# Two-layer decoder on one core: the cross-attention loop with its K, V and maximum work in other slots

### What does this kernel compute?

```python
def _L0_xattn_ref(Q, K, V, ...):          # Q: normed x (16,56,128); K = V = ctx (16,1500,128); 16 heads of 8
    q = _split_heads(Q @ W_q.T + b_q)
    k = _split_heads(K @ W_k.T + b_k)
    v = _split_heads(V @ W_v.T + b_v)
    scores = jnp.einsum('bhqd,bhkd->bhqk', q, k) / jnp.sqrt(jnp.float32(D_K))
    probs = jax.nn.softmax(scores, axis=-1)
    ctx = jnp.einsum('bhqk,bhkd->bhqd', probs, v)
    return ctx.reshape(B, S, H * d) @ W_o.T + b_o
```

### Which lines change?

The three thirds of V (for b+1) go to slots 0, 3 and 6, the three of K (for b+2) to slots 1, 4 and 7, each at the end of its slot. They were in slots 1, 5, 9 and 3, 7, 11. The first scores of a slot are issued next to each other between scores and outputs; FIRST changes, so that slots 2, 5, 8 and 9 have three. The context of b+3 is fetched ahead of the second third of the K parts, and no longer ahead of the last. ScalarE copies V out of PSUM with one instruction a third (VectorE did it with four additions); the bias of V is added later, to the attention's output.

```diff
-FIRST = (2, 3, 2, 3, 2, 3, 2, 3, 2, 2, 0, 0)
+FIRST = (2, 2, 3, 2, 2, 3, 2, 2, 3, 3, 0, 0)
+V_AT, K_AT = (0, 3, 6), (1, 4, 7)
...
+        BV = sb("BV", [128, 1])
...
+                             (XWO[:, :], x_wo), (BV[:, 0:1], rows[0:1, R_BV:R_BV + D].rearrange("o d -> d o")), ...
...
                 for n in range(THIRDS):
-                    if n == THIRDS - 1 and more:
+                    if n == 1 and more:
                         load_ctx(b + 3, 1 - u)
                     stack_third(b + 2, u, n)
...
                     if kt > 0:
                         scores(b, u, kt)
-                    if next_too and FIRST[kt]:
-                        first_scores(b + 1, 1 - u, q)
-                        q += 1
-                    if next_too and kt % 4 == 1:
-
-                        pe.wait_ge(cross_kf, THIRDS * (b + 2) + (kt // 4 if second_too else 0))
-                        project_v(b + 1, 1 - u, kt // 4)
-                    if second_too and kt % 4 == 3:
-                        pe.wait_ge(cross_v, THIRDS * (b + 1) + kt // 4 + 1)
-                        project_k(turn + 1, u, kt // 4)
-                    if next_too and FIRST[kt] == 3:
-                        first_scores(b + 1, 1 - u, q)
-                        q += 1
+                    if next_too:
+                        for _ in range(FIRST[kt]):
+                            first_scores(b + 1, 1 - u, q)
+                            q += 1
                     if kt > 0:
                         outputs(b, u, kt - 1)
-                    if next_too and FIRST[kt]:
-                        first_scores(b + 1, 1 - u, q)
-                        q += 1
+                    if next_too and kt in V_AT:
+                        n = V_AT.index(kt)
+                        if n == 0 or second_too:
+                            pe.wait_ge(cross_kf, THIRDS * (b + 2) + n)
+                        else:
+                            pe.wait_ge(cross_v, THIRDS * (b + 1) + n)
+                        project_v(b + 1, 1 - u, n)
+                    if second_too and kt in K_AT:
+                        n = K_AT.index(kt)
+                        pe.wait_ge(cross_v, THIRDS * (b + 1) + n + 1)
+                        project_k(turn + 1, u, n)
...
+            def take_v(b, u, n):
+                act.wait_ge(cross_v_proj, THIRDS * b + n + 1)
+                copy(VX[u][0:KN, 4 * n:4 * n + 4, 0:XG * VW].rearrange("p k (h w) -> p k h w", w=XD + 1)[:, :, :, 0:XD],
+                     ps[0:KN, 7, :].rearrange("p (k h w) -> p k h w", k=4, w=XD)).then_inc(cross_v, 1)
...
-                copy(CNT.rearrange("p a b -> p (a b)"), ps[:, 5, 0:2 * TILE]).then_inc(tail_ctxS, 1)
+                nc.scalar.activation(CNT.rearrange("p a b -> p (a b)"), ps[:, 5, 0:2 * TILE], ACT.Identity, bias=BV[:, 0:1])\
+                    .then_inc(tail_ctxS, 1)
...
                     if kt > 0:
                         exponentials(b, kt)
-                    if second_too and kt % 4 == 3:
-                        take_k(b + 2, u, kt // 4)
+                    if next_too and kt in V_AT:
+                        take_v(b + 1, 1 - u, V_AT.index(kt))
+                    if second_too and kt in K_AT:
+                        take_k(b + 2, u, K_AT.index(kt))
...
             def cross(b, u):
                 q = 0
                 for kt in range(KT):
-                    for k in range(FIRST[kt]):
+                    for _ in range(FIRST[kt]):
                         maximum(b + 1, q)
                         q += 1
-                        if k == 0 and kt % 4 == 1:
-                            take_v(b + 1, 1 - u, kt // 4)
                     if kt == KT - 3:
                         shift(b + 1)
```

More of the change, by code:

```diff
@@ L317, in _ @@
                              (WQS.rearrange("p a b -> p (a b)"), x_wq), (XWK[:, :], x_wk), (XWV[:, :], x_wv),
-                             (XWO[:, :], x_wo), (FW1[:, :, :], f_w1.rearrange("e p h -> p e h")),
+                             (XWO[:, :], x_wo), (BV[:, 0:1], rows[0:1, R_BV:R_BV + D].rearrange("o d -> d o")), (FW1[:, :, :], f_w1.rearrange("e p h -> p e h")),
                              (FW2[:, :, :], f_w2.rearrange("e (j p) d -> p (e j) d", p=128))):
@@ L474, in self_attention @@
                     ins.then_inc(attn_pv, 1)
-                pe.wait_ge(load_rest_w, 160)
+                pe.wait_ge(load_rest_w, 176)
                 for u in (0, 1):
@@ L1030, in _ @@
             stacks(N2 - 1)
+            act.wait_ge(cross_cleared, 3)
             for n in range(THIRDS):
+                take_v(0, 0, n)
                 take_k(1, 1, n)
@@ L1305, in _ @@
             self_attention(N2 - 1, ahead=False, last=True)
[L1308 to L1317, removed]
             def maximum(b, q):
@@ L1347, in _ @@
             for n in range(THIRDS):
-                take_v(0, 0, n)
                 for q in range(n * XG, (n + 1) * XG):
```

### What does the profiler show before the change?

The page is one execution under the profiler, slowest core; times in us unless marked ns, Lnnn a source line. Parts: engine busy times, 40 slices in busy tenths (PEclk is TensorE's granted clock), DMA queues, the critical chain, the costliest instruction groups (busy, mean ns, idle before and its releaser), DMA issues.

```text
span 1115.8 us, 26952 instructions
## 1 busy us (share of the span) xinstructions
PE 930.6 (83%) x10592; PEld 717.2 (64%) x10592; DVE 606.4 (54%) x1410; ACT 464.2 (42%) x678; POOL 285.9 (26%) x232
## 2 busy tenths in 40 slices
PE   6988657689999999999998988867677977985898
PEld 5777543366666666666666777745566866975588
DVE  3444545456666666666666355555555445324625
ACT  3466542255555555555555545423212021221132
POOL 3123302223333333333332010023204334330000
PEclk9999885699999999999999899977668989976899
DMA  8000027557777777777776060000000000000000
GB/s 281 2 0 0 1 77 147 114 126 153 152 151 151 151 153 159 155 155 156 155 155 125 2 226 0 1 20 0 0 1 1 1 0 0 0 2 19 1 1 17
DMA packets 71587, 84.02 MB, mean 75 GB/s; under 512 B 4588, under 2 KB 65012, under 8 KB 71540
## 3 DMA queue, kind: packets, MB, share of 16 engines
q1 hardware_dynamic: 71542, 83.39, 32.9%
HBM read 64.46 MB, written 18.91 MB: 75 GB/s over the span
## 4 chain that ended last, share of the span: by engine, by line
PE 31%; issue 23%; DMA 17%; POOL 10%; DVE 7%; ACT 7%; SPq 3%; POOLq 0%; ACTq 0%; DVEq 0%
PE ps L223 30%; DMA k_parts<-arena 9%; DMA arena<-k_parts 7%; SPq L357 2%; POOL arena L1229 2%; ACT arena L898 2%; PE ps L411 2%; POOL rstd L277 1%; POOL arena L296 1%; POOL arena L292 1%; POOL arena L293 1%; ACT QS L916 1%; POOL sm L1208 1%; POOL arena L1235 1%; DVE arena L1314 1%
## 5 line engine op out<-in xcount | busy, mean ns | idle before, releaser
L223 PE MATMUL ps<-arena 125*32 125x112 f32 (+8 forms) x6832 | 416.9, 270 | 34.8 <-ACT arena L898 12.2
L223 PEld LDWEIGHTS ps<-arena 125*32 125x32 f32 (+4 forms) x6832 | 325.7, 140 | 133.8 <-issue 100.7
L1321 DVE TENSOR_REDUCE arena<-ps 112x1 f32<-112x500 f32 x384 | 252.7, 677 | 144.8 <-PE ps L223 143.9
L1004 ACT ACTIVATE arena<-ps 125x896 f32<-125x896 f32 x192 | 176.2, 918 | 163.8 <-PE ps L223 162.8
L898 ACT ACTIVATE arena<-ps 128x1024 f32<-128x1024 f32 (+7 forms) x121 | 88.5, 745 | 262.3 <-PE ps L223 135.8
L223 PE MATMUL ps<-arena,QS 96*112 96x500 bf16 x384 | 159.3, 425 | 17.9 <-DMA arena<-k_parts 11.4
L223 PEld LDWEIGHTS ps<-QS,arena 97*125 97x125 bf16 x1536 | 122.5, 141 | 19.8 <-issue 6.9
L223 PE MATMUL ps<-QS,arena 97*125 (+1 forms) x1536 | 127.3, 226 | 1.1 <-ACT QS L898 1.1
L292 POOL TENSOR_TENSOR arena<-arena 128x500 f32<-128x500 f32 x45 | 51.1, 1136 | 296.7 <-ACT arena L991 296.7
L411 PE MATMUL ps<-CT,arena 128*128 128x128 f32 x352 | 60.2, 320 | 51.0 <-DVE arena L1496 11.8
L223 PEld LDWEIGHTS ps<-arena,QS 96*112 (+1 forms) x384 | 50.8, 134 | 71.5 <-issue 36.9
(11 more groups left out here) (145 smaller groups left out, 841.3 us busy)
## 6 DMA issues: line engine op xcount, KB each, us to landing
k_parts<-arena SPq DMA_DIRECT2D x48, 375.0 KB, 3.4
arena<-k_parts SPq DMA_DIRECT2D x48, 375.0 KB, 5.1
arena<-in_ctx_t SPq DMA_DIRECT2D x16, 750.0 KB, 6.9
arena<-k_parts SPq DMA_DIRECT2D x48, 250.0 KB, 5.7
arena<-k_parts SPq DMA_DIRECT2D x48, 125.0 KB, 5.8
arena<-in_l_w SPq DMA_DIRECT2D x1, 2048.0 KB, 12.7
FW<-in_f_w SPq DMA_DIRECT2D x1, 1024.0 KB, 7.5
arena<-in_a_wq SPq DMA_DIRECT2D x1, 512.0 KB, 4.3
```

The source lines that it names most:

```text
L223: return nc.tensor.matmul(o, lhsT, rhs, start=start, stop=stop, **kw)
L1004: nc.scalar.activation(PX[kt % 2][0:KN].rearrange("p (a h) q -> p a (h q)", a=2), ps[0:KN, 2 * (kt % 2):2 * (kt % 2) + 2, 0:4 * XQ], ACT.E ...
L1321: nc.vector.tensor_reduce(MX[0:XQ, q % XG, q // XG:q // XG + 1], ps[0:XQ, 5 + q % 2, 0:KC], AX.X, ALU.max)\
```

### What were the times without the change?

| | |
|---|---|
| time, median of 3 runs | 1118.87 us (1115.04 to 1123.41) |
| span of the profiled execution | 1115.8 us (its own time is not listed apart from the runs) |
| TensorE (PE) busy | 930.6 us, 83% |
| TensorE weight loads (PEld) | 717.2 us, 64% |
| VectorE (DVE) | 606.4 us, 54% |
| ScalarE (ACT) | 464.2 us, 42% |
| GpSimd (POOL) | 285.9 us, 26% |
| first-score maxima on VectorE (L1321) | 384 of 677 ns, 252.7 us |
| chain that ended last | PE 31%, issue 23%, DMA 17%, POOL 10% |

### What happened to the run time?

Change in run time: +0.89%.

The changed kernel takes 1128.46 us (median of 4 runs, 1126.76 to 1134.39), the one before in the same comparison 1119.19 us (4 runs). The ratio is 1.0089, with a 95% interval of 1.0053 to 1.0125: slower by 0.9%, about 9 us.

What follows compares the result with a forecast made beforehand. The prediction took TensorE to bound the loop; its terms summed to +0.35 us a turn, about 5 us over fifteen turns, less some 2 us for the first turns, giving 1122 us, range 1104 to 1138 us.

Steps and rivals of the forecast that it cites:

- DMA waits out and bank waits in: Loop on TensorE: waits for stacked K and context go; where three first scores stand together, the third waits for a bank.
- the sum (+0.35 us a turn): One turn of the loop: -1.45 - 0.3 - 1.0 + 2.8 + 0.3 = +0.35 us, about 5 us over fifteen turns.
- The waits for DMA: TensorE's waits for the stacked K and the context, both taken as gone: 1.45 us a turn less.
- The four bank waits: In four slots a turn the third first score waits about 0.7 us for the first's bank: 2.8 us a turn more.
- the 0.47 us after which TensorE could go on: Two first scores side by side take only 0.47 us of PE; the bank is free about 1.15 to 1.2 us after the start.
- The wait for the shift at the turn's end: K no longer fills slot 11, so PE waits there for the shift: some 0.3 us a turn more.
- the credit of 1.0 us: Part of the added bank waits was taken as waits slots already had elsewhere, such as the shift's: 1 us a turn less.
- a credit of 0.3 us for VectorE's copy of V: VectorE no longer copies V between maxima: about 0.3 us a turn less, by estimate.
- both waits: First scores' wait for the stacked K, 8.0 us in twelve turns, and K projection's wait for the context, 9.3 us.
- 2 us of gain: First turns of the loop: the earlier K helps, some 2 us less.

### Why was the prediction right, and where its sum was wrong?

**The main cause.** The kernel became slower by 0.9% because three first scores side by side need three banks and have two: the third waits for VectorE to read the first. In the profile of the changed kernel this is 26.8 us in 11.6 turns, 0.58 us each time and 2.3 us a turn, with the slot's outputs behind it, while the DMA waits that disappeared from the profile had been 17.3 us in twelve turns, 1.44 us a turn. Three runs show it: with the first scores kept apart again and all else of the change left in, 1106.98 us; with the changed kernel's maxima over half the columns, 1113.34 us; with the side-by-side order alone put into the kernel before, 1143.72 us, against 1120.93 us of that kernel in the same comparison.

**The forecast** was 1122 us (1104 to 1138), no change within 1%; 1128.46 us came out, at +0.9%, with an interval that reaches to +1.25%. The mechanism was the one foreseen, DMA waits out and bank waits in, and the sign of the sum (+0.35 us a turn) was right. The steady turns lost 0.84 us each.

**The sum by its terms, for one turn.** The waits for DMA were put at -1.45 us; they measured -1.44. The four bank waits were put at 2.8 us (0.7 each); the profile lists 2.3 (0.58 each). Most of this difference is one of counting: the profile counts from the modelled end of the two scores ahead, 0.59 us after they began, the forecast from the 0.47 us after which TensorE could go on. Counted as the forecast did, the third comes 0.67 us late (1.14 less 0.47), 2.7 us a turn, so these waits were sized well. The wait for the shift at the turn's end, put at +0.3, measured +0.17. The term that was mis-sized is the credit of 1.0 us for "a wait that slots had before in other places, such as that of the shift at the turn's end". Besides the DMA, the old profile had only 3.7 us of PE waits in twelve turns, 0.31 us a turn, of which 2.5 us were for the shift; they went, but a credit of 0.3 us for VectorE's copy of V had used them up already, so this credit had no wait behind it. The miss is only 0.49 us a turn because the terms of the added waits came out somewhat smaller than forecast. With 2.3 us for the bank waits the measured terms add to +0.73 us, with 2.7 to +1.1; +0.84 came out, so the remaining 0.1 to 0.3 us, on one side or the other, is not accounted for by any row. The old kernel's waits besides the DMA, for the shift and for the maxima:

```profile
PE ps L223 <- DVE arena L1329: 2.5, 12, 0.2
PE ps L223 <- DVE arena L1321: 1.2, 6, 0.2
```

**The DMA waits went, but in the queue's old order little of their 1.45 us could be won.** The prediction took both waits as gone because K is projected and the context fetched earlier. Their absence from the changed kernel's profile does not show that: with the side-by-side order alone, K and the context as before, they are absent too, since a TensorE held up by the banks finds its data ready. For the stacked K the test is the changed kernel with the first scores apart. There PE waited for it 17.4 us in twelve turns, and a turn took 26.95 us, only 0.41 less than the 27.36 of the kernel before. The cause is another than before. In the kernel before, SyncE's queue waited half its time for GpSimd's parts; with the earlier K and the scores apart it waits for nothing but its own stores, 214.9 us in twelve turns, and what remains is the queue's own order. It stores a third, waits for it, issues its loads, and only then stores the next, so the store runs behind 750 KB of loads: its median landing went from 3.1 us in the kernel before to 6.1 us. With each store issued ahead of the previous third's loads, the landing was 3.5 us, the wait was gone, a turn took 25.24 us and the kernel 1085.07 us. So the expected gain was given back in two layers, the bank wait on top and the queue's chain beneath it. For the context, putting its fetch back to the old place in the changed kernel left the wait at 0.1 us and the time at 1129.84 us. So the earlier fetch, on which the prediction counted, is not needed there; whether K's new slots or the bank waits keep that wait away stays open.

The Trainium skill's page "DMA: Bandwidth & Descriptors" says, under "Two DMAs through the same engine are not ordered", that the issuer must wait for the first transfer's semaphore before it issues one that depends on it; the wait itself must therefore stay, and no run here leaves it out: what putting each store ahead of the loads moved is only the work issued in between. The Trainium skill's page "PSUM — Partial Sum Buffer" says under "PSUM bank collisions raise a hardware error" that accesses of two engines are to be kept apart by semaphores for each bank; the 0.58 us wait is what this guard costs here, and no run let two engines meet in a bank.

**At the loop's two ends** 2 us of gain were forecast for the first turns. The first turn ended 3.9 us later than before (ScalarE's copy of its outputs at 244.72 in place of 240.84 us), since K's first third now asks in slot 1 for a context that lands at about the same time. PE's waits for it, before and after (200 to 240 us):

```profile
PE ps L223 <- DMA arena<-in_ctx_t: 6.6, 1, 6.6
PE ps L225 <- DMA arena<-in_ctx_t: 9.6, 1, 9.6
```

The second turn won 2.4 us of this back, the gain that was foreseen, so that 1.5 us were lost by its end. Not foreseen was the turn after the twelve: it fell from 29.49 to 24.76 us. That the two ends and the stages behind the loop together came out 0.9 us shorter, not far from the forecast's 2 us, is therefore luck. In the kernel before, PE waits in that last turn 2.2 us for the stacked K and then runs for about 10 us with matmuls nearly twice as long. PE's waits in the old kernel there (599 to 630 us):

```profile
PE ps L223 <- DMA arena<-k_parts: 2.2, 1, 2.2
...
PE ps L223 <- DVE arena L1321: 0.2, 1, 0.2
```

and its busy times and granted clock around it (the last three numbers of a row are the clock as a share of 2.4 GHz, the DMA share and GB/s):

```profile
599.00:611.00 12.00, 11.68 (x163) 8.39 (x159) 10.62 (x23) 5.60 (x7) 4.49 (x5) 1.00 0.64 124
611.40:625.40 14.00, 11.80 (x117) 8.37 (x117) 6.92 (x14) 3.35 (x4) 0.00 (x0) 0.63 0.11 20
625.40:629.00 3.60, 3.38 (x74) 2.49 (x73) 0.45 (x3) 3.33 (x4) 0.00 (x0) 1.00 0.02 5
```

The mean of 0.63 over the 14 us is that of a stretch mostly at 1.2 GHz, the lower level, and outputs' 16 matmuls take 0.98 us there where they take 0.59 elsewhere. The changed kernel has no such wait and a clock of 1.00 in the whole turn. The order of the work does not explain it: with the side-by-side order alone, V in its old slots, the same turn has no wait for DMA either, a clock of 1.00, and takes 25.54 us; with V in its new slots and the first scores apart it takes 23.85 us, also at 1.00. At the loop's start, too, low clock follows a pause in the kernel before: the 6.6 us without a matmul there are followed by 9 us at 0.50. That the low clock comes from the pause was not tried by itself. Nor was the 2.3 us behind the loop looked into; the runs of either kernel spread by 8 us.

### What carries over to other kernels?

Work that rotates through n buffers can be issued at most n deep without waiting for its consumer: before grouping such work, compare the consumer's turnaround (here 1.14 us from one score's start to a free bank) with the time until the buffer is needed again, and leave other work between where it is shorter. A wait that disappears from a profile need not be gone, since a new and longer wait ahead of it lets the slower party catch up; only taking the new wait away shows which. In a queue that stores, waits and loads, look at what stands in front of each store: once the bank waits were gone here, the order of issue alone was worth 1.7 us a turn (26.95 to 25.24).

### What was not expected of the hardware?

Halving the columns of a maximum out of PSUM does not halve it: 675 ns for 500 columns, 414 ns for 250, so about 150 ns of it do not depend on the length, by an estimate from these two lengths (675 - 2 x (675 - 414)). The groups of VectorE in the changed kernel and in the one with the halved maxima (busy, mean ns):

```profile
L1321 DVE TENSOR_REDUCE arena<-ps 112x1 f32<-112x500 f32 x281 | 177.3, 675 | 149.9 <-PE ps L225 149.8
L1321 DVE TENSOR_REDUCE arena<-ps 112x1 f32<-112x250 f32 x288 | 109.2, 414 | 209.6 <-PE ps L225 209.6
```

And one pause of 2.2 us in TensorE's work was followed by about 10 us at the lower of its two clock levels, and the turn with that pause took 4.7 us longer than the changed kernel's and 3.9 us longer than that of the kernel that differs from it in the order of its first scores (29.49, 24.76 and 25.54 us).
